# Graph attention in a fused graph network: scatters spread over five stages, edge counts moved forward, softmax weights applied on another engine

**Profiler page.** How to read it: one execution, slowest core, us unless ns; L and a number is a source line. 1 busy time by engine, 2 the same in 40 slices (tenths; PEclk the granted TensorE clock), 3 DMA queues, 4 the chain that set the end, 5 groups by cost and what they waited for, 6 DMA issues and landing times. The chain is left out here.

```text
span 6871.5 us, 87731 instructions
## 1 busy us (share of the span) xinstructions
PE 4877.9 (71%) x17676; PEld 2707.8 (39%) x17676; DVE 4032.1 (59%) x10592; ACT 2767.0 (40%) x5430; POOL 4421.9 (64%) x4556
## 2 busy tenths in 40 slices
PE   6102666999999987701977039467989967699996
PEld 1002444554454545500345013244546534344443
DVE  7200113777788877723878149685557767555554
ACT  0000113645546447700036000593247734466664
POOL 4776777775771754374731757576657678567777
PEclk6555556999999999955569555557999988899998
DMA  2002666655656559941879338698989967522221
GB/s 54 1 1 88 206 206 196 200 165 186 202 175 221 186 163 376 358 124 45 129 206 352 85 70 141 202 323 297 372 288 367 348 210 225 180 79 95 95 93 64
DMA packets 893602, 1266.47 MB, mean 184 GB/s; under 512 B 156362, under 2 KB 392683, under 8 KB 893224
## 3 DMA queue, kind: packets, MB, share of 16 engines
q1 hardware_dynamic: 779592, 1082.97, 48.7%
q0 software_dynamic: 113760, 180.91, 9.4%
HBM read 643.58 MB, written 621.04 MB: 184 GB/s over the span
## 5 line engine op out<-in xcount | busy, mean ns | idle before, releaser
L1133 POOL DMA_INDIRECT att_msg<-table_rw,place_src x392 | 400.0, 1021 | 364.8 <-DVE att_msg L1213 239.8
L608 DVE TENSOR_TENSOR T_xh<-T_p,lin_b 128x512 f32<-128x512 f32 x98 | 67.8, 692 | 828.3 <-PE T_p L590 828.3
L1334 POOL DMA_INDIRECT node_dram<-place_node,place x392 | 402.7, 1027 | 138.1 <-issue 138.1
L583 PE MATMUL T_t<-ident,T_xh 128*128 128x128 f32 x392 | 109.1, 434 | 515.4 <-DMA T_xh<-in_x 515.4
L619 POOL DMA_INDIRECT table_xh<-T_xh,place x392 | 381.4, 973 | 135.8 <-issue 110.4
L2118 POOL DMA_INDIRECT out_x<-F_out,place_node x392 | 392.2, 1001 | 111.5 <-issue 110.6
L1460 ACT ACTIVATE Y_elu_ex<-Y_x,place_bn 128x512 f32<-128x512 f32 x196 | 160.9, 821 | 636.2 <-DMA Y_x<-turned_b 320.2
L836 DVE SCALAR_TENSOR_TENSOR G_cand<-G_hn_,gate_b,G_r 128x512 f32<-128x512 f32 x294 | 220.7, 751 | 282.8 <-issue 186.7
L2137 PE MATMUL F_h<-F_x4T,ffn 128*128 128x512 f32 x784 | 373.8, 608 | 9.2 <-DMA F_x3T<-turned_d 9.2
L2175 ACT ACTIVATE F_hid<-F_h,ffn_b 128x512 f32<-128x512 f32 x392 | 269.5, 688 | 262.0 <-PE F_h L2137 260.2
L689 POOL DMA_INDIRECT G_msg<-table_rb,place_src x200 | 238.2, 1191 | 212.5 <-PE G_m L727 119.7
(11 more groups left out here) (362 smaller groups left out, 14610.8 us busy)
## 6 DMA issues: line engine op xcount, KB each, us to landing
turned_a<-G_out SPq DMA_DIRECT2D x196, 256.0 KB
table_ra<-G_rows_o SPq DMA_DIRECT2D x196, 256.0 KB
table_rw<-N_out SPq DMA_DIRECT2D x98, 264.0 KB
table_rw<-Y_out SPq DMA_DIRECT2D x98, 264.0 KB, 4.1
turned_c<-M_res SPq DMA_DIRECT2D x100, 256.0 KB
Y_x<-turned_c SPq DMA_DIRECT2D x100, 256.0 KB
C_part<-share SPq DMA_DIRECT2D x100, 256.0 KB
table_rb<-T_xh SPq DMA_DIRECT2D x98, 256.0 KB
```

The lines of the kernel that those rows point to most:

```text
L1133: pool.indirect_dma_start(out=T.msg[:, t, :], out_offset=None, in_=rows, in_offset=bass.IndirectOffsetOnAxis(ap=R.src[:, t:t + 1], axis=0) ...
L1334: pool.indirect_dma_start(out=R.node_dram, out_offset=bass.IndirectOffsetOnAxis(ap=R.place[:, b, q:q + 1], axis=0), in_=R.node[:, b, q:q + ...
```

**Old kernel.**

| | us |
|---|---|
| median of 3 runs (6871.62 to 6881.04) | 6876.05 |
| the profiled execution: its time | 6873.26 |
| its span in the profile | 6871.5 |
| POOL busy | 4421.9 (64%) |
| DVE busy | 4032.1 (59%) |
| ACT busy | 2767.0 (40%) |
| scatters of node numbers, line 1334, x392: busy | 402.7 |
| gathers of messages, line 1133, x392: busy | 400.0 |

**Computes.**

```python
def _gat(x, src, dst, W, a_src, a_dst, b):        # 4 heads of 32 features
    xw = (x @ W).reshape(n, H, FH)
    al_s = jnp.einsum('nhf,hf->nh', xw, a_src)
    al_d = jnp.einsum('nhf,hf->nh', xw, a_dst)
    e = jax.nn.leaky_relu(al_s[src] + al_d[dst], NEG_SLOPE)
    m = jax.ops.segment_max(e, dst, num_segments=n)
    ee = jnp.exp(e - m[dst])
    den = jax.ops.segment_sum(ee, dst, num_segments=n)
    alpha = ee / den[dst]
    out = jax.ops.segment_sum(alpha[:, :, None] * xw[src], dst, num_segments=n)
    return out.reshape(n, H * FH) + b
...
h = jax.nn.elu(_bn(_gat(x, src, dst, W1, a1_src, a1_dst, b1), g1, beta1))
h = jax.nn.elu(_bn(_gat(h, src, dst, W2, a2_src, a2_dst, b2), g2, beta2))
...
inv_cnt = (1.0 / jnp.maximum(cnt, 1.0))[:, None]  # cnt: edges that end in a node
```

**Change tried.** The edge counts of layer 1 are computed ahead of the messages' use and stored first, from another buffer; the node-number scatters go into a function that five stages call with a share of the tiles each (48, 116, 64, 48, 116); the product of messages and weights is made by 16 activations a block on ScalarE, one for each tile and head, where VectorE made it by one operation.

```diff
+def number_nodes(pool, R, sem, tiles):
+    for t in range(*tiles):
+        pool.indirect_dma_start(out=R.node_dram, out_offset=bass.IndirectOffsetOnAxis(ap=R.place[:, t // 4, t % 4:t % 4 + 1], axis=0),
+                                in_=R.node[:, t // 4, t % 4:t % 4 + 1], in_offset=None,
+                                bounds_check=NPOS - 1, oob_is_err=False).then_inc(sem, 16)
+    pool.wait_ge(sem, 16 * (tiles[1] - tiles[0]))
...
 # attend_weights, GpSimd: behind the 196 gathers
+            number_nodes(pool, R, numbered, numbered_tiles)
...
 # attend_weights, SyncE
+            if share_out is not None:
+                sp.wait_ge(share_ready, 1)
+                sp.dma_start(share_out[0, 0:SLOTS].rearrange("(c e) -> c e", e=EL), edge[0:EC, :]).then_inc(share_stored, 16)
             sp.wait_ge(factored, 1)
...
 # attend_weights, VectorE: moved here, ahead of the wait for the gathered logits
+            n = 1
+            if share_out is not None:
+                link(dve.memset(mx[:, :], 1.0))
+                link(dve.tensor_tensor_scan(t1[:, :], keep, mx[:, :], 0.0, ALU.mult, ALU.add))
+                settle(1, kf, False, ALU.mult, ALU.add, 0.0, t1[:, :], t1)
+                link(dve.reciprocal(t1[:, :], t1[:, :]))
+                link(dve.scalar_tensor_tensor(out=edge[:, :], in0=nxt, scalar=0.0, in1=t1[:, :], op0=ALU.is_equal, op1=ALU.mult))
+                dve.sem_inc(share_ready, 1)
+                n = 2
             link(dve.tensor_scalar(lin[:, :], keep, BIG, -BIG, ALU.mult, ALU.add))
             dve.wait_ge(l_turned, 1)
...
             dve.sem_inc(factored, 1)
-            if n_scans == 5:
-                link(dve.memset(lin[:, :], 1.0))
-                link(dve.tensor_tensor_scan(t1[:, :], keep, lin[:, :], 0.0, ALU.mult, ALU.add))
-                settle(4, kf, False, ALU.mult, ALU.add, 0.0, t1[:, :], t1)
...
 # attend_sum, GpSimd
-            for b in range(part * NBLK // 2, (part + 1) * NBLK // 2):
-                for q in range(4):
...
+            number_nodes(pool, R, numbered, tiles)
             pool.wait_ge(finished, 1)
...
 # attend_sum, in place of weigh on VectorE
+        @block.scalar
+        def _(act):
+            for b in range(AB):
+                after(act, turned, At(b), 1, 1 - DEEP)
+                for q in range(4):
+                    for h in range(HEADS):
+                        f = slice(h * FH, (h + 1) * FH)
+                        ins = act.activation(wm[b % DEEP][:, q, f], T.msg[:, 4 * b + q, f], ACT.Copy, scale=T.weights[:, 4 * b + q, h:h + 1])
+                ins.then_inc(weighed, 1)
...
-            flow(dve, only, (2, weigh), (1, scan), (0, edges), (0, loop), (0, add), (0, count))
+            flow(dve, only, (1, scan), (0, edges), (0, loop), (0, add), (0, count))
...
 # elu_project
+        @block.gpsimd
+        def _(pool):
+            number_nodes(pool, R, numbered, tiles)
...
 # graph_kernel
+            attend_weights(nc, C, R, T, "A1", rw, tb, factors, share, (0, 48))
+            attend_sum(nc, C, R, T, "M1", factors, tb, tc, cols[0:3], (48, 164))
+        elu_project(nc, C, R, (tc, tb), td, rw, (164, 228))
...
+            attend_weights(nc, C, R, T, "A2", rw, td, factors, None, (228, 276))
+            attend_sum(nc, C, R, T, "M2", factors, td, tc, cols[3:6], (276, NT))
```

More of the change, by code:

```diff
@@ L1098, in __init__, with attend_weights @@
         self.msg, self.weights = sb("msg", [P, ET, RW]), sb("weights", [P, ET, HEADS])
-def attend_weights(nc, C, R, T, name, rows, w_in, factors, share_out):
+def attend_weights(nc, C, R, T, name, rows, w_in, factors, share_out, numbered_tiles):
     with Stage(nc, name) as st:
@@ L1110, in attend_weights @@
         kf, kb, x, es, t1, mx, lin, loop, edge = (st.sb(n, [ER, EL]) for n in ("kf", "kb", "x", "es", "t1", "mx", "lin", "loop", "edge"))
-        factored, f_stored = st.sem("factored"), st.sem("f_stored")
+        factored, f_stored, numbered = st.sem("factored"), st.sem("f_stored"), st.sem("numbered")
         part = st.sb("part", [P, 8, HEADS, EC])
@@ L1126, in attend_weights @@
         tiles = -(-E // P)
-        n_scans = 5 if share_out is not None else 4
         @block.gpsimd
@@ L1152, in _ @@
             if share_out is not None:
-                sp.wait_ge(share_ready, 1)
-                sp.dma_start(share_out[0, 0:SLOTS].rearrange("(c e) -> c e", e=EL), lin[0:EC, :]).then_inc(share_stored, 16)
                 sp.wait_ge(share_stored, 16)
@@ L1178, in _ @@
             carry(0, kb, t1, 0, 1)
+            n = 1
+            if share_out is not None:
+                carry(1, kf, t1, EL - 1, 0)
+                n = 2
             pe.wait_ge(parted, 8)
             spread(l_ps, lambda j: chunks(part, j, 0), l_turned)
-            carry(1, t1, mx, EL - 1, 0)
-            carry(2, kb, t1, 0, 1)
+            carry(n, t1, mx, EL - 1, 0)
+            carry(n + 1, kb, t1, 0, 1)
             pe.wait_ge(w_ready, 1)
@@ L1187, in _ @@
             ins.then_inc(w_turned, 1)
-            carry(3, kf, t1, EL - 1, 0)
-            if n_scans == 5:
-                carry(4, kf, t1, EL - 1, 0)
+            carry(n + 2, kf, t1, EL - 1, 0)
         @block.scalar
@@ L1270, in _ @@
             link(dve.tensor_scalar(t1[:, :], kf[:, :], BIG, -BIG, ALU.mult, ALU.add))
-            settle(1, t1, False, ALU.add, ALU.max, -BIG, mx[:, :], mx)
+            settle(n, t1, False, ALU.add, ALU.max, -BIG, mx[:, :], mx)
             link(dve.tensor_tensor(loop[:, :], mx[:, :], es[:, :], ALU.max))
-            fill(2, lambda b, s: loop[:, s], mx[:, :])
+            fill(n + 1, lambda b, s: loop[:, s], mx[:, :])
             link(dve.tensor_tensor(x[:, :], x[:, :], mx[:, :], ALU.subtract))
@@ L1279, in _ @@
             link(dve.tensor_tensor_scan(t1[:, :], keep, x[:, :], 0.0, ALU.mult, ALU.add))
-            settle(3, kf, False, ALU.mult, ALU.add, 0.0, t1[:, :], t1)
+            settle(n + 2, kf, False, ALU.mult, ALU.add, 0.0, t1[:, :], t1)
             link(dve.tensor_tensor(t1[:, :], t1[:, :], es[:, :], ALU.add))
@@ L1283, in _ @@
             link(dve.reciprocal(t1[:, :], t1[:, :]))
+            if share_out is not None:
+                dve.wait_ge(share_stored, 16)
             link(dve.scalar_tensor_tensor(out=edge[:, :], in0=nxt, scalar=0.0, in1=t1[:, :], op0=ALU.is_equal, op1=ALU.mult))
@@ L1288, in _, with attend_sum @@
             dve.sem_inc(factored, 1)
-            if n_scans == 5:
-                link(dve.memset(lin[:, :], 1.0))
-                link(dve.tensor_tensor_scan(t1[:, :], keep, lin[:, :], 0.0, ALU.mult, ALU.add))
-                settle(4, kf, False, ALU.mult, ALU.add, 0.0, t1[:, :], t1)
[L1293 to L1298, removed]
+def attend_sum(nc, C, R, T, name, factors, w_in, out, which, tiles):
     with Stage(nc, name) as st:
@@ L1383, in _ @@
             dve.wait_ge(low_set, 1)
[L1385 to L1388, removed]
             def scan(at, kind):
@@ L1479, in turned_source, with elu_project @@
     return lambda at, kind: block_t(tables[kind == "B"], number_of(at, kind))
-def elu_project(nc, C, R, sources, w_out, rows_out):
+def elu_project(nc, C, R, sources, w_out, rows_out, tiles):
     with Stage(nc, "Y1") as st:
@@ L1491, in elu_project @@
         pr = Projection(st, C, R, 1, yT, elu.done)
+        numbered = st.sem("numbered")
         block = st.block()
+        @block.gpsimd
+        def _(pool):
+            number_nodes(pool, R, numbered, tiles)
         @block.sync
@@ L2284, in graph_kernel @@
             T = Attention(nc, attention, 1)
-            attend_weights(nc, C, R, T, "A1", rw, tb, factors, share)
-            attend_sum(nc, C, R, T, "M1", factors, tb, tc, cols[0:3], 0)
-        elu_project(nc, C, R, (tc, tb), td, rw)
+            attend_weights(nc, C, R, T, "A1", rw, tb, factors, share, (0, 48))
+            attend_sum(nc, C, R, T, "M1", factors, tb, tc, cols[0:3], (48, 164))
+        elu_project(nc, C, R, (tc, tb), td, rw, (164, 228))
         with ExitStack() as attention:
             T = Attention(nc, attention, 2)
-            attend_weights(nc, C, R, T, "A2", rw, td, factors, None)
-            attend_sum(nc, C, R, T, "M2", factors, td, tc, cols[3:6], 1)
+            attend_weights(nc, C, R, T, "A2", rw, td, factors, None, (228, 276))
+            attend_sum(nc, C, R, T, "M2", factors, td, tc, cols[3:6], (276, NT))
         elu_norm(nc, C, R, (tc, td), ta, tb, ra)
```

**Outcome.** About level: a run takes 0.42% more time than it did.

The changed kernel takes 6905.95 us (median of 5 runs, 6901.47 to 6910.47), the kernel before 6878.73 us in its 5 runs beside it. The ratio is 1.0042, 95% interval 1.003 to 1.0055: 0.4% slower. The profiled execution took 6905.05 us with a span of 6903.2.

The account below looks back on a forecast made before the run. The M stages, ended by GpSimd's scatters before, would end with their block pipeline, near TensorE's pace. M stages -26, A1 -2.5, A2 +11.5, Y1 +3 sum to -14, or 6862 us, between 6836 and 6886.

Parts of the forecast that it names:

- the +3 us for them: Y1: its 64 scatters are hidden for GpSimd, but the DMA engines are already full; estimated cost +3 us.
- +11.5 in A2: End of A2: 48 scatters behind the last gather make M2 begin at about 4078.5 instead of 4067.0, +11.5 us.
- -2.5 in A1: A1: scatters end at about 3247, where the edge share left before, so earlier counting brings only about 2.5 us.
- 62: A2: 48 scatters at 1.3 us each, from the last gather's start at 4010.6 to an end near 4074.
- 4.5: End of A2: scatters end near 4074, complete near 4075.5, and M2 begins some 3 us later, at about 4078.5.
- its own rule: A2's delay from the scatters' end near 4074 to M2's start at about 4078.5, not applied to A1.
- -26 together: M1 and M2: with 116 scatters GpSimd falls off the path, so about 13 us go in each, -26 us.
- M1's wait: End of M1 before: statistics aggregated at 3507.6, closing power operation only at 3525.4, behind 196 scatters; about 13 us go.
- 4.0 to 5.1 us a block: M stages: 16 ScalarE activations of 128x32 at 0.25 to 0.32 us each, about TensorE's pace.
- The slow side that I named: M stages: at 0.36 us an activation, 5.8 us a block, kernel about 6930 us; slower by over 0.2% had 0.24.

**Why the prediction was wrong.**

The forecast was 6862 us, between 6836 and 6886, and faster; measured were 6905.95 us and 0.4% slower.

**The main cause: the 64 scatters put into Y1.** Y1, the stage that normalises and projects all blocks and whose DMA engines were already full, grew from 213.9 to 258.8 us. With these scatters moved into M1 and M2 it took 212.0 us and the whole kernel 6874.5 us. The step that failed is the +3 us for them: I saw that the engines were full, and then gave the scatters next to nothing without working it out. In fact the stage's transfers ran at 181 GB/s instead of 354 for as long as the scatters ran, and the engines were shown as full throughout, so the share doesn't tell useful from stalled time. The scatters' own packets took 4.4% of the engines' time; each packet of the loads and stores took about twice as long. What it depends on was measured by itself: 64 gathers of 128 four-byte numbers in their place made Y1 only 3.7 us longer than it is with neither, 64 scatters of 128 rows of 512 bytes 11.3 us, the 4-byte scatters themselves 46.8 us. So it is that the writes into DRAM are tiny, not their number, not GpSimd's work, and not that they are scattered. The long rows also lay further apart in DRAM, so writes of 4 bytes that are far apart stay untested. What happens to such a write inside the transfer engine or the memory isn't visible in the trace and was not measured.

The Trainium skill, "DMA: Bandwidth & Descriptors", section Specifications, gives at least 512 bytes as the transfer for line rate and says that below it the engine does a read-modify-write. The measurements agree in that 512-byte writes cost only their bytes and 4-byte writes far more; that a read and a write back are made is not shown, and 4-byte reads cost little.

**The A stages (gathers, then softmax weights): forecast +11.5 in A2 and -2.5 in A1, measured +21.0 and +10.5.** That scatters behind the gathers would become the last work of the stage was right. Their size was not: 48 of them cost 20.8 us in A1 and 21.2 in A2, against a run in which M1 and M2 had all scatters. Two terms were too small. The 48 scatters took 68.3 us in A2 and 68.4 in A1 where I had counted 62. From the end of the last one to the next stage 6.8 us passed in A2 and 7.8 in A1, where I had counted 4.5. In A1 the forecast also broke its own rule: 4.5 us behind its end of the scatters, 3247, the next stage begins at 3251.5, 1 us later than before (3250.5) and not 2.5 earlier. The early edge counts did make A1 10.3 us shorter in the run with all scatters in M1 and M2; in the changed kernel the scatters used that up.

**The M stages (products and sums): forecast -26 together, measured -56.4.** The mechanism was right: GpSimd's queue of scatters ended the stage, and with 116 left it no longer does. The size was under half. In M1 the statistics waited 14.9 us for the power operation before (end 3510.45, power 3525.36) and 0.35 after. The change to the next stage, from VectorE's last operation to the next load, fell from 6.6 us (3527.0 to 3533.6) to 1.1 (3519.5 to 3520.6). The statistics themselves came some 8 us earlier (249.0 us after the first load, 257.1 before). In M2 the wait was 25.4 us before (4313.47 to 4338.91) and 0.35 after, the change again 6.6 and 1.1, and the statistics came 2.5 us later. I had put M1's wait in for M2 unread and left the change of stage out; with all scatters back in M1 it is there again (8.2 us from the power operation to the next load, as before, and 2.7 in the changed kernel). Why late scatters lengthen it is not shown. Nor are these 8 us traced to a cause: by run and stage the statistics came 243.7 to 263.5 us after the first load, and not in the order of the number of scatters. What is shown is that scatters load the DMA engines there too: at about 140 GB/s the share in M1 is 0.81 with them and 0.44 after the last.

**The product on ScalarE: no cost, as forecast, and no gain.** Forecast were 4.0 to 5.1 us a block, about TensorE's pace; measured were 3.5, less than the range, with TensorE's period unchanged at 4.76 us at a granted clock of 0.50, the lower of its two levels. With only the product put back on VectorE the kernel took 6903.8 us and M1 254.9 us against 254.8. The slow side that I named, a slow ScalarE, did not come.

In sum the profiled stages show +10.5 - 28.3 + 44.9 + 21.0 - 28.1 = +20.0 us. The medians lie 27.2 us apart; the rest lies in stages before and after that the change doesn't touch, and was not traced to a cause. The errors partly cancelled: the M stages gained 30 us more than forecast, which hid part of what Y1 (42 us) and the A stages (22.5 us) cost beyond theirs. Without Y1's scatters the change is level with the kernel before, and with all scatters in M1 and M2 it is 0.12% faster: the spreading gained less in the M stages (56.4 us) than the three others lost (76.4).

**What to carry to other kernels.**

Work on an engine that is idle in a stage is not free there when its transfers share a resource that the stage has used up. Before moving small scatters, look at which stage has DMA to spare, and count 4-byte writes to DRAM by what they take from others (46.8 us for 64 scatters in a full stage here), not by their bytes. A late transfer that the stage waits for costs more than its own duration: here the next stage began 6.8 and 7.8 us after the last scatter's end. When work is moved off a stage's end, read the end of every stage it leaves and every stage it goes to; the wait read in M1 was 14.9 us and the one in M2, not read, 25.4.

**What the runs showed of the hardware.**

- 8192 writes of 4 bytes (64 scatters) halved the other transfers of the core for 85 us, 181 GB/s for 354, while their own packets took 4.4% of the DMA engines' time; as many 4-byte reads left 343, and with as many 512-byte writes the whole ran at 357, theirs included.
- A scatter issued beside VectorE's scan in A1 took 2.82 us on GpSimd; beside the 6.55 us reciprocal it took its usual 0.98. The Trainium skill, "GPSIMD Engine Reference", section 1. Specifications, says that GpSimd shares SBUF interfaces with VectorE and that instructions of VectorE with two SBUF inputs contend; the scan reads two tiles and the reciprocal one, so these rows agree. It isn't the scan alone: in A1 and A2 of the changed kernel a scatter that started while VectorE ran a scan or another wide operation on two tiles in SBUF ended 0.79 to 0.92 us after that operation, while beside the reciprocal none was longer than usual. These waits make up the 6 us by which 48 scatters there took longer than 62.
- Sixteen activations of 128x32 with a scale column took 3.5 us a block on ScalarE, 217 ns each (347.5 us for 1600), though one alone is listed with 306 ns: they overlap.
